# SyncE waits for each counts piece to land before it issues the next

### Which function is being tuned?

```python
h = relu(layernorm(x))
norm = dis[row] * dis[col]                       # degrees of the edge list
for _ in range(3):                               # layer 1: three smoothing steps
    h = segment_sum(h[row] * norm, col); acc += h
x = x + acc / 4
x = x + sage(relu(layernorm(x)), edge_weight)    # layer 2: weighted mean over edges
x = x + cheb_gru(relu(layernorm(x)))             # layer 3: two more products with edge weights
x = x + edge_attention(relu(layernorm(x)))       # layer 4: 4 heads, softmax over edges
```

### What does the change do?

While the step is the first one, or the stage is EARLY or MIDDLE, SyncE waits after each piece until it has landed, and only then goes on to the next wait for a free slot and the next issue. The same holds for the four kept pieces of block 4. Later pieces are issued as before.

```diff
                     sp.dma_start(ring[:, slot, 0:tiles, part], piece_of(dram, n, q, tiles)[:, :, part]
                                  ).then_inc(piece_landed[slot], 16)
-
-            def keep(dram, n, qs):
+                    if prop in (0, EARLY, MIDDLE):
+                        sp.wait_ge(piece_landed[slot], 16 * loaded[prop, n, q][0] + 16)
+
+            def keep(dram, n, qs, singly=False):
                 r = KEPT.index(n)
                 for q in qs:
                     sp.dma_start(resident[r][q], piece_of(dram, n, q)).then_inc(kept_landed[r][q], 16)
+                    if singly:
+                        sp.wait_ge(kept_landed[r][q], 16)
...
                     if n in KEPT and prop in loads_of(n) and prop == 0:
                         sp.wait_ge(xs_ready, NC)
-                        keep(dram, n, range(PIECES - 1))
+                        keep(dram, n, range(PIECES - 1), singly=True)
```

### What did one profiled run look like?

The page is one execution under the profiler, slowest core; times in us unless marked ns, Lnnn a source line. Parts: engine busy times, 40 slices in busy tenths (PEclk is TensorE's granted clock), DMA queues, the critical chain, the costliest instruction groups (busy, mean ns, idle before and its releaser), DMA issues. The chain is left out here.

```text
span 2348.5 us, 39784 instructions
## 1 busy us (share of the span) xinstructions
PE 1321.7 (56%) x12540; PEld 746.0 (32%) x12540; DVE 1704.6 (73%) x4271; ACT 616.7 (26%) x1672; POOL 1566.4 (67%) x1193
## 2 busy tenths in 40 slices
PE   3233332332323333223325775388899989999998
PEld 3222222222222222222221222243344443333334
DVE  8999999999999999999991000123231269999996
ACT  0000000013132332313111011210010238777774
POOL 2888888888888888888887877700000048888885
PEclk9999999999999999999998897699999989999997
DMA  6666666556666666665449999789997875333332
GB/s 221 192 188 168 182 184 192 115 112 168 200 166 196 168 168 172 171 210 121 112 113 325 310 374 298 249 309 367 391 380 269 322 214 153 108 107 105 105 107 56
DMA packets 250070, 473.87 MB, mean 202 GB/s; under 512 B 130597, under 2 KB 139980, under 8 KB 240108
## 3 DMA queue, kind: packets, MB, share of 16 engines
q1 hardware_dynamic: 109996, 221.22, 27.6%
q10 hardware_dynamic: 25488, 245.78, 26.2%
q0 software_dynamic: 114480, 5.67, 12.5%
HBM read 304.68 MB, written 167.91 MB: 201 GB/s over the span
## 5 line engine op out<-in xcount | busy, mean ns | idle before, releaser
L1545 POOL DMA_INDIRECT table<-held x782 | 1217.3, 1557 | 299.9 <-issue 270.2
L837 DVE SCALAR_TENSOR_TENSOR resident<-banks,ring,resident 128x128 bf16<-128x128 f32 (+9 forms) x790 | 694.6, 948 | 0.0
L1216 PE MATMUL banks<-ring,resident 128*128 128x6 bf16 x4290 | 127.0, 167 | 802.2 <-DVE held L854 802.2
L1746 DVE TENSOR_TENSOR resident<-resident,banks 128x1024 f32<-128x1024 f32 (+1 forms) x350 | 366.0, 1085 | 27.4 <-POOL resident L1815 20.1
L1216 PEld LDWEIGHTS banks<-ring,resident 128*128 128x128 bf16 x4290 | 120.4, 104 | 815.1 <-DVE held L854 815.1
L571 ACT ACTIVATE held<-held 128x128 f32<-128x128 f32 x575 | 171.9, 301 | 769.1 <-DMA weights_dram<-held 736.9
L1815 POOL TENSOR_SCALAR resident<-resident 128x1024 f32<-128x1024 f32 (+1 forms) x350 | 320.2, 933 | 76.2 <-ACT resident L1713 76.1
L1713 ACT ACTIVATE resident<-banks 128x1024 f32<-128x1024 f32 (+1 forms) x350 | 302.1, 914 | 92.6 <-PE banks L1838 92.5
L1480 PE MATMUL banks<-ring,scaled 128*64 128x512 f32 x970 | 254.0, 629 | 58.6 <-DMA ring<-counts_dram 49.7
L1599 POOL DMA_DIRECT2D parts_dram<-scaled x7 | 5.4, 778 | 360.8 <-DVE scaled L1066 360.6
L1164 PE MATMUL banks<-ident,held 128*128 128x128 f32 x790 | 187.5, 424 | 2.1 <-DVE held L816 2.1
(11 more groups left out here) (246 smaller groups left out, 1545.4 us busy)
## 6 DMA issues: line engine op xcount, KB each, us to landing
table<-acc ACTq DMA_DIRECT2D x100, 800.0 KB
held<-table ACTq DMA_DIRECT2D x24, 3200.0 KB
ring<-weights_dram SPq DMA_DIRECT2D x60, 1280.0 KB, 9.5
ring<-counts_dram SPq DMA_DIRECT2D x51, 1280.0 KB, 16.1
counts_dram<-c_tile ACTq DMA_DIRECT2D x25, 1600.0 KB, 5.5
weights_dram<-held ACTq DMA_DIRECT2D x25, 1600.0 KB
c_tile<-counts_dram SPq DMA_DIRECT2D x150, 256.0 KB, 2.7
table<-held POOLq DMA_INDIRECT x782
```

Of the source, the lines that this page charges most:

```text
L837: ins = nc.vector.scalar_tensor_tensor(equal[b][:, OWN_AT[j]:OWN_AT[j + 1]], key_row[b][:, 0:(j + 1) * P], keys[:, bass.ds(g * G + j, 1)], ...
L1216: nc.tensor.matmul(sums, equal[b][:, at:at + P], parts_g[:, b, j, :], start=False, stop=True, skip_group_check=True)
L1545: nc.gpsimd.indirect_dma_start(out=table, out_offset=bass.IndirectOffsetOnAxis(ap=cell[:, slot, j:j + 1], axis=0), in_=amount[:, slot, j, ...
L1746: ins = nc.vector.tensor_tensor(att[:, j, pairs[f], 0:W], att[:, j, pairs[f], 0:W], times, ALU.mult)
```

### How long did it take before?

| what | value |
|---|---|
| time, median of 3 | 2349.96 us (2348.31 to 2350.42) |
| profiled execution: its own time | 2350.24 us |
| profiled execution: span | 2348.5 us |
| PE / DVE / ACT / POOL busy | 1321.7 / 1704.6 / 616.7 / 1566.4 us |
| SyncE issues its first counts piece | 1240.47 us |
| last scatter is issued by GpSimd | 1520.19 us |
| time between two scatter issues, no stall | 1.86 us |
| DMA rate from 1240 to 1520 us | 320 GB/s |

### What was predicted before the run?

SyncE's pieces, one at a time (221 us plus some 70), finish EARLY near 1532 us; past TensorE's slack the stretch ends near 1582 instead of 1543 us, 39 us later, with unchanged work behind: 2389 us, range 2345 to 2432.

### Did it help?

Change in run time: +2.3%.

The changed kernel takes 2400.73 us (median of 4, 2398.80 to 2406.21) against 2349.14 us for the kernel before, measured beside it: ratio 1.0228, 95% interval 1.0208 to 1.0248, so about 52 us slower. The profiled execution took 2398.80 us and has a span of 2397.1 us.

The account below looks back on a forecast made before the run.

Parts of the forecast that it names:

- The price of a piece: SyncE's stream from 1240 us: 3.6 us transfer plus 2.4 us latency, with contention 7.7 us a piece.
- a round 70 us for such contention: Added to 221 us for the pieces up to EARLY's end, as ScalarE's tile traffic and the scatters compete.
- A slack of about 24 us, then passing on: TensorE before tile 22: about 24 us of delay is absorbed, the rest passes through tiles 22, 23 and 24.
- The scatters' gain, hidden: GpSimd's scatters, 1240 to 1520 us: 18 of 22.7 us lost to late landings return, hidden behind the later stream.
- The rest of the stretch: From use of tile 20 to the last tile's products: about 46 us, against 95 before, ending near 1582 us.
- the gate over tile 20: Tile 22's split can start only after tile 20 is used, and takes some 13 us.

### Why was the prediction right, and what it had wrong?

The forecast was 2389 us with a range of 2345 to 2432; measured were 2400.73. The changed kernel reads 1.28 MB pieces of counts for TensorE one at a time, where the kernel before keeps several reads under way in a ring of 5 slots; EARLY is the last large part of TensorE's work that they feed.

**Main cause.** With one piece in flight, SyncE's stream pays the whole time from issue to landing of each of 38 pieces, so it feeds TensorE 86.5 us later (the last EARLY piece at 1526.27 us instead of 1439.76), and that is more than the slack behind it. With two pieces in flight, the waits otherwise kept, the kernel took 2351.58 us, ratio 1.0006 (0.9995 to 1.0017) to the kernel before: the loss of 52 us vanished, and EARLY's last matmul was at 1445.1 us, against 1444.1 before the change and 1530.1 with one piece in flight.

**The price of a piece: right.** The prediction had 3.6 us of transfer, 2.4 us of latency and some contention, 7.7 us a piece, and the stream done near 1532 us. Measured: 38 pieces from 1239.8 to 1526.2 us, 7.5 us each, against 5.2 before (199.3 / 38) and 5.3 with two in flight. The 38 landings add up to 275 us, and SyncE waited 11 us between them for other things. Most pieces beside which nothing large ran landed in 5.5 to 5.9 us. Ten pieces that ran beside the table loads and stores of ScalarE's queue took 8.7 to 14.4 us each, some 57 us more in all than at 5.8. The prediction had added a round 70 us for such contention; that this came out near is in part luck, as its one row was misread: the 1.28 MB read into `c_tile` that took 9.0 us ran beside ScalarE's stores, not beside a load of the table. No run separates what the bare latency costs from what a single piece loses beside ScalarE's traffic. The Trainium skill, "DMA: Bandwidth & Descriptors", section "Anatomy of one DMA — SWDGE (gpsimd) path", gives a fixed part of about 2.0 us and 436 KB per us behind it for GpSimd's path, by which a piece would take 5.0 us, an estimate; these pieces are SyncE's, and the trace's 5.5 to 5.9 us is a little above it. The reason that the Trainium skill gives there, that the semaphore moves only when the last byte is confirmed, is one that no run here separates.

**A slack of about 24 us, then passing on: right in kind.** The prediction took it that the delay costs nothing until TensorE's use of tile 20, which ScalarE's split of tile 22 needs, comes too late. Before the change TensorE waited 31.5 us for tile 22. It had used tile 20 by 1450.2 us, and the split began at 1476.40, when a store to `weights_dram` had landed:

```profile
1476.40 0.31 ACT L571 ACTIVATE held<-held 128x128 f32<-128x128 f32 x1 [50.03 <-DMA weights_dram<-held]
```

So the slack was 26 us; the split took 10.5 us where the prediction had 13. After the change the wait was 5.7 us, and the split stood on the chain behind tile 20, at 1535.89 us. It began 59.5 us later than before, yet the stretch ended 49.9 us later: some 10 us more were absorbed behind it. Before the change the loads of tiles 23 and 24 had still waited for scatters there. With only the last 22 pieces one at a time, EARLY's last matmul was 46 us late, at 1490.5 us, and the time rose by just 12.7 us (2362.88).

**The scatters' gain, hidden: right.** Predicted were 18 us; the last scatter came 15.6 us earlier (1504.62 instead of 1520.19), and the chain no longer touches it.

**The rest of the stretch: the mis-sized term.** From the use of tile 20 to the end of the last tile's products the prediction counted 46 us, so that they would end at 1582 us, against 1543 before the change. It was 58 us (1535.9 to 1593.8), 12 us more. The load of tile 23 took 18.4 us, where I had reckoned with the 10.8 of tile 24's load before the change: 7.6 of the 12 us. Behind it two things ended within 0.2 us of each other: the load of tile 24, 15.6 us instead of 10.8, its last part copied at 1590.97 us, and the products of tile 23 and MIDDLE, 7.6 and 12.2 us one behind the other, until 1591.1, which I had taken to fit beside that load. Why both loads were slower: in the kernel before each waits for scatters, and ScalarE's stores of the tile before have landed by then; here each is issued 2 to 3 us behind two such stores of 1.6 MB and runs beside them. With 12 us more the forecast would have been 2401, close to the measured time.

**What the prediction did not see: two more ways for the delay.** It knew only the gate over tile 20. With the products of tile 20 moved ahead of EARLY, which takes that gate away, the time was 2408.38 us (1.0245, 1.0213 to 1.0277), no better, because the four MIDDLE pieces behind EARLY, still one by one, and the loads behind them ended as late. With the waits behind MIDDLE's pieces taken away alone it was 2394.61, with both edits 2386.55 us, still 37 us over the kernel before. In the trace with both edits the remainder goes straight through TensorE's own order: EARLY, then tiles 21 and 22, then the copy of tile 23, then the load of tile 24. So a good part of the loss needs no gate over tile 20 at all. How large it is stays open: of the 34 us by which the stretch ended late in that trace, 9 are the load of tile 24, 20.2 us instead of 10.8, and 10 came with the edit, as the load of tile 23 now ran among the EARLY pieces and EARLY's last matmul was at 1540.2 us instead of 1530.1. No run takes either away by itself.

### What carries over to other kernels?

A wait for the landing between two issues leaves a single transfer under way and costs its latency each time; two in flight were enough here to hide it (5.3 us a piece instead of 7.5), and the kernel before, with several, was no faster. Before costing such a wait, find the consumer's slack in its own idle rows, and follow the delay past it through every path that runs beside the first, as taking away one gate gained nothing while another path was as late. For transfers that the delay pushes together, take a duration measured in company, not the shortest one: here a table load that no longer had to wait for scatters caught up with the stores issued just before it.

### What did the runs show of the hardware that I had not expected?

The load of a 3.2 MB tile of the table took between 10.8 and 22.4 us, by what moved beside it. The megabytes below are those that the two queues moved while it ran; ScalarE's include the load itself (3.28 MB in the record), the rest is its stores of the tile before. Tile 24 is loaded in two parts, and its rows are those of the later part, from issue to landing.

| kernel and load | ScalarE's queue, MB | SyncE's queue, MB | load, us |
|---|---|---|---|
| before, tile 24 | 3.28 | 0 | 10.8 |
| tile 20 ahead of EARLY, tile 23 | 3.28 | 2.01 | 13.3 |
| changed, tile 24 | 5.38 | 0 | 15.6 |
| no waits behind MIDDLE, tile 23 | 5.94 | 0.59 | 16.6 |
| changed, tile 23 | 6.55 | 1.20 | 18.4 |
| tile 20 ahead of EARLY and no waits behind MIDDLE, tile 24 | 6.55 | 1.11 | 20.2 |
| waits for the last 22 pieces only, tile 24 | 6.55 | 1.58 | 22.4 |

ScalarE's own stores slowed the load even where SyncE moved nothing, and a load beside SyncE's reads alone was slower too. The bytes do not settle it all, as the rows with 18.4 and 20.2 us show. The smaller transfer suffers more: a 1.28 MB piece, mostly 5.5 to 5.9 us alone, took 19.98 us beside the load of tile 24 and the stores of tile 23. DMA view of the changed kernel while tile 23 was loaded, 1549.17 to 1567.56 us (packets, MB, share of the 16 engines):

```profile
q10 hardware_dynamic: 432, 6.55, 83.9%
q1 hardware_dynamic: 483, 1.20, 16.6%
```

The two queues moved about as many packets, but ScalarE's were some six times as large. In the Trainium skill, "DMA: Bandwidth & Descriptors", section "Queues, rings and completion order", an engine turns between its queues one whole packet at a time; these counts fit that, though no run here varied the packet size, and the packets that the profile counts need not be the ones that this sentence means.

TensorE's granted clock: in the first 1240 us the record has 1.00 (the 2.4 GHz level) for the kernel before and 0.51 (near the 1.2 GHz level) for the changed one, yet the 790 f32 products of 128 x 128 took 424 ns on average in both, and TensorE was busy for 383.6 and 382.6 us. One timed execution of the changed kernel had a mean clock of 0.956 and took 2400.21 us, another 0.702 and 2398.80 us. So the clock record of that stretch does not explain the loss. Behind it the granted clock was 0.79 before and 0.77 after the change from 1240 to 1520 us. From 1530 to 1600 us it was 0.95 and 0.83; the 49 products of tile 23, behind 15.8 us of idle time, took 5.36 us there (0.68 from 1565 to 1580 us), against 4.30 us behind 20.7 us of idle time in the kernel before (0.76 from 1510 to 1525 us). That is about 1 us of the 52.
